# One decoder layer on one core: the key projection folded into the query's weight, and the order of the projections rewritten

## Chip, cores and metric

The kernel runs on one core of a Trainium2 chip. The metric is the device time of one execution in microseconds (us), the median of several runs. Engines are called as in the profile: PE (TensorE matmuls), PEld (TensorE weight loads), DVE (VectorE), ACT (ScalarE), POOL (GpSimd), SP (SyncE, which here only issues DMAs).

## The reference

Three sublayers, each on the layer norm of x (4 batches of 512 rows, width 256, float32): a decaying sum with an input and an output projection, a cross attention on `ctx`, and a mixture of experts.

```python
x = x + tanh(conv(silu(ln(x) @ W_in.T + b_in)) @ W_out.T + b_out)     # conv runs over the 4 batches
Q  = ln(x) @ Wq.T + bq;  K = ctx @ Wk.T + bk;  V = ctx @ Wv.T + bv
w  = softmax(where(mask, -1e9, Q @ K.T / 16))
x  = x + w @ V
# feed forward on f = ln(x): one shared expert, and the best 2 of 8 routed experts with weights
x  = x + shared(f) + sum_over_the_top_2(weight * expert(f))
```

## The kernel before

The program is written engine by engine, with semaphores by hand, so the order on each engine is the order of the text. It has four stages.

**Projections (lines 943 to 1010 on PE).** `first_stage(t)` runs over the four batches t. On PE it holds, in this order: `turn` of the normalised rows xn0 (8 transposes, L936), the input product (4 float32 matmuls of 512 columns), `key(t+1)` (4 such matmuls), `query_turn(t-1)`, the output product (8 matmuls of 256 columns), `query(t-1)` (4 of 512) and `value(t+1)` (8 of 256). All of these matmuls carry line 929, the helper `sum_over`; each float32 matmul stands as two instructions in the trace. Ahead of the loop stand key(0) and value(0). ACT copies one half of each turned tile out of PSUM (L459, L443), makes the silu (L462), the tanh (L469) and adds the key and query biases (L454, L448); DVE copies the other half (L664, L660), forms the decaying sum h (L675) and z (L683), adds the value bias (L651), and computes the statistics and the normalised rows (L616 to L629); POOL raises the variance to the power -1/2 (`root`, L380) and adds the tanh to x (L387). xn1, the normalised rows for the query, is one buffer of four row tiles; the transposed keys kT take 128 x 4096 floats of the space that experts 4 to 7 get later.

**Attention (lines 1013 to 1062).** 16 row tiles g, two in flight: scores (query times kT, into bank g % 2), on DVE `softmax_front` (L710: scores plus mask fill, with the row maximum), on ACT exp (L485), on PE the turn of the probabilities and their product with v, on DVE `residual` (L727 to L732), `norm_moments` and `normalised` (L629 twice), on POOL one `root`. ACT's `fill` (L481) turns the mask bytes into -1e30 or 0.

**Routing and shared expert (lines 1064 to 1130, DVE from line 779).** PE runs `shared_up` and `shared_down` for four batches; DVE works out the routing and then the slot of each row; POOL sends the rows to their slots with 32 indirect DMAs (L411). The shared sums of batch 0 use banks 6 and 7 for all four row tiles, so PE waits for DVE (`s_x3`) between the second and the third (line 1114). DVE computes the table of tile experts (L853 to L856) ahead of the first shared sums. SP writes x into `sums` per batch (L317), waits for the last of the sent rows, loads six tiles of slots (L325) and then the experts' down weights: `ew_down` has 8 parts, of which 0 to 3 lie over the rows that POOL sends and 4 to 7 each over one batch of x. All of them are issued behind the slot loads:

```python
for r in range(RING):
    load(0, r)
for e in range(E // 2):
    load_down(sp, e)
for t in range(B - 1):
    sp.wait_ge(s_begun[t], 16)
    load_down(sp, E // 2 + t)
```

**Experts (lines 1136 to 1210).** 39 tiles of 128 slots. PE computes gate(0) and up(0), then waits for `s_x3` and for seven of the down weights (`pe.wait_ge(s_dn, 16 * (E - 1))`, line 1183), and goes through `step`: gate(i+1), the turn of tile i+2, the turn of the hidden tile, up(i+1), down(i). POOL adds each tile into `sums` (L420), and SP copies `sums` to the output at the end.

Of the kernel before, what the change touches and what calls it, by code (L numbers as in the profile page):

```python
# [9 lines left out]
ALU = mybir.AluOpType  # L10
# [3 lines left out]
P = 128  # L14
# [17 lines left out]
HEAD = 1  # L32
# [8 lines left out]
def decoder_layer(nc, a, out):  # L41
    ctx = ExitStack()
    with ctx:
# [68 lines left out]
        kT = kv[:, 0:DC * B * S].rearrange("p (c n) -> p c n", c=DC)  # L112
# [33 lines left out]
        xn0, xn1 = view(0, QT, D), view(1024, QT, D)  # L146
        xn0T, xn1T = view(2048, DC, S), view(3072, DC, S)
        u, h = view(4096, DC, S), view(5120, DC, S)
        z, th = view(6144, 2, 2, D), view(7168, 2, 2, D)

# [8 lines left out]
        with nc.sbuf_tensor("mask_fill", [P, 2, S], F32) as mask_fill:  # L159
# [14 lines left out]
        best = sb("best", [P, TOP_K, NT])  # L174
        first = sb("first", [P, NT])
# [34 lines left out]
        s_kp, s_k, s_vp, s_v, s_qp, s_q = (  # L210
            sem(n) for n in ("k_product", "k_made", "v_product", "v_made", "q_product", "q_made"))
# [53 lines left out]
        def _(sp):  # L265
# [6 lines left out]

            sp.dma_start(w1["w_k"], chunked(a["wkT"])).then_inc(s_w["w_k"], 16)
            context(0)
            rows_of(0)
            sp.dma_start(w1["w_v"], chunked(a["wvT"])).then_inc(s_w["w_v"], 16)
            sp.dma_start(w1["w_in"], chunked(a["w_inT"])).then_inc(s_w["w_in"], 16)
            context(1)
            sp.dma_start(w1["w_out"], chunked(a["w_outT"])).then_inc(s_w["w_out"], 16)
            rows_of(1)  # L280
            sp.dma_start(w1["w_q"], chunked(a["wqT"])).then_inc(s_w["w_q"], 16)
            for t in range(2, B):
                context(t)
                rows_of(t)
# [35 lines left out]
            for t in range(B - 1):  # L320
                begin_sums(t)

# [107 lines left out]
        def _(act):  # L430

            act.sem_inc(s_ey, 2)
            act.sem_inc(s_q, HEAD)
# [7 lines left out]
            def query_copies(t, at=0):  # L441
                act.wait_ge(s_x1T, 2 * t + 1)
                nc.scalar.activation(xn1T[:, 0, :], bank[at][:, :], ACT.Copy).then_inc(s_x1Ta, 1)  # L443

            def query_bias(t, at=4):
                for c in range(DC):
                    act.wait_ge(s_qp, 2 * t + c + 1)
                    nc.scalar.activation(qT_featT[t][:, c, :], bank[at + c][:, :], ACT.Identity,  # L448
                                         bias=bias_q[:, c:c + 1]).then_inc(s_q, 1)

            def key_bias(t):
                for c in range(DC):
                    act.wait_ge(s_kp, 2 * t + c + 1)
                    nc.scalar.activation(kT[:, c, bass.ds(t * S, S)], bank[4 + c][:, :], ACT.Identity,  # L454
                                         bias=bias_k[:, c:c + 1]).then_inc(s_k, 1)

            def first_stage(t, begun):
                act.wait_ge(s_x0T, 2 * t + 1)
                nc.scalar.activation(xn0T[:, 0, :], bank[0][:, :], ACT.Copy).then_inc(s_x0Ta, 1)  # L459
# [3 lines left out]
                if t + 1 < B:  # L463
                    key_bias(t + 1)
                if begun:
                    query_copies(t - 1)
# [3 lines left out]
                if begun:  # L470
                    query_bias(t - 1)

            key_bias(0)
            first_stage(0, False)
# [27 lines left out]
            query_copies(B - 1, at=2)  # L502
# [102 lines left out]
        def _(dve):  # L605
# [28 lines left out]

            dve.wait_ge(s_x[0], 16)
# [3 lines left out]
            norm_apply(batch_tiles(x, 0), batch_tiles(xn0, 0), mv0, rs0, s_rs0, 0, s_xn0)  # L639
            dve.wait_ge(s_gamma, 1)  # L640
            nc.vector.tensor_scalar(decay[:, :], gamma[:, :], -1.0, 1.0, ALU.mult, ALU.add).then_inc(s_decay, 1)
            dve.wait_ge(s_w["w_out"], 16)
# [5 lines left out]
            dve.wait_ge(s_small, 16 * SMALL)  # L648
            def value(t, half):
                dve.wait_ge(s_vp, 2 * t + half + 1)  # L650
                nc.vector.tensor_tensor(v[:, bass.ds(t * QT + 2 * half, 2), :],  # L651
                                        bank[2 + half][:, :].rearrange("p (a d) -> p a d", a=2),
                                        over_two(bias_v), ALU.add).then_inc(s_v, 1)

            def query_norm(t):
                norm_apply(batch_tiles(x, t), batch_tiles(xn1, 0), mv1, rs1, s_rs1, t, s_xn1)

            def query_copies(t, at=0):
                dve.wait_ge(s_x1T, 2 * t + 2)
                nc.vector.tensor_copy(xn1T[:, 1, :], bank[at + 1][:, :]).then_inc(s_x1Tv, 1)  # L660

            def first_stage(t, begun, more):
                dve.wait_ge(s_x0T, 2 * t + 2)
                nc.vector.tensor_copy(xn0T[:, 1, :], bank[1][:, :]).then_inc(s_x0Tv, 1)  # L664
                if begun:
                    query_norm(t - 1)
# [578 lines left out]
```

## Time and profile before

| | us |
|---|---|
| runs shown (3) | 477.62, 478.29, 479.37; median 478.29 |
| the profiled execution's own time | 477.77 |
| its span, first to last instruction | 476.0 |
| PE / DVE / ACT / POOL busy | 436.1 / 215.9 / 155.4 / 129.6 |
| mean granted TensorE clock | 0.975 of full |

The span is what the trace shows; 1.8 us of the execution's own time lie around it. Busy time is a sum over instructions, and an engine's share is an average over stages with different limits.

### The profile page before, as it was taken

The page shows a single profiled execution, that of the slowest core. Times are in us where ns is not written, and L with a number is a line of the kernel's source. Part 1 is how long each engine was busy: PE and PEld are TensorE (multiplying, and loading weights), DVE is VectorE, ACT ScalarE, POOL GpSimd, SP SyncE. Part 2 cuts the span into 40 slices and gives each one's busy share as a digit, 9 for nine tenths or more (in the row PEclk, how much of TensorE's full clock was granted, in tenths as well). Part 3 has the DMA queues.
Part 4 walks back from the last instruction along what each step waited for, and adds up shares of the span by engine and source line. Part 5 has one row for each costly group of instructions (what it writes and reads, how often), then busy time and mean ns, then how long its engine had stood idle before and what let it go on. Part 6 is the DMA issues. An engine that isn't in the chain of part 4 may idle for free.

```text
span 476.0 us, 6469 instructions
## 1 busy us (share of the span) xinstructions
PE 436.1 (92%) x1978; PEld 337.6 (71%) x1979; DVE 215.9 (45%) x519; ACT 155.4 (33%) x294; POOL 129.6 (27%) x125
## 2 busy tenths in 40 slices
PE   4979999989999999799996999999999999999970
PEld 1564665556777777687884888888888888888850
DVE  2644656538767658474572353233323323323310
ACT  1422232456555545234250332222222223222210
POOL 2121212201101010687710142232233223223230
PEclk9997999999999999999998899999999999999995
DMA  7999022000000045324368133233332323323225
GB/s 236 395 331 280 6 83 99 11 11 13 12 17 17 2 136 217 113 78 145 127 191 286 28 57 55 44 55 50 52 55 45 55 50 49 55 45 55 26 30 187
DMA packets 37460, 45.23 MB, mean 95 GB/s; under 512 B 3360, under 2 KB 30752, under 8 KB 37408
## 3 DMA queue, kind: packets, MB, share of 16 engines
q1 hardware_dynamic: 29440, 35.34, 23.1%
q0 software_dynamic: 7152, 9.34, 11.9%
q10 hardware_dynamic: 848, 0.28, 0.3%
q8 instruction: 12, 0.20, 0.2%
q14 instruction: 8, 0.07, 0.0%
HBM read 28.24 MB, written 18.82 MB: 99 GB/s over the span
## 4 chain that ended last, share of the span: by engine, by line
PE 58%; issue 19%; POOL 9%; DVE 5%; DMA 3%; ACT 2%; SPq 2%; POOLq 1%; DVEq 0%
PE bank L929 51%; POOL slot_in L411 8%; PE bank L1163 4%; DMA ew_down<-in_down_w 2%; PE bank L1142 2%; DMA early<-in_ctxT 1%; SPq L261 1%; PE bank L936 1%; DVE st L616 1%; DVE work L664 1%; ACT L538 1%; POOL rs L380 1%; POOL x L387 1%; SPq L325 1%; DMA slot_in<-rows_all,slot 1%
## 5 line engine op out<-in xcount | busy, mean ns | idle before, releaser
L420 POOL DMA_INDIRECT sums<-work x39 | 62.0, 1589 | 163.3 <-ACT work L580 160.9
L903 DVE COPY work<-bank 128x512 f32<-128x512 f32 x39 | 27.0, 691 | 110.1 <-PE bank L1163 110.1
L929 PE MATMUL bank<-ew_high,row_high 128*128 x156 | 72.6, 466 | 4.4 <-issue 4.4
L929 PE MATMUL bank<-ew_down,work 128*128 x312 | 73.8, 379 | 0.9 <-DVE work L903 0.9
L929 PEld LDWEIGHTS bank<-ew_down,work 128*128 128x128 f32 x312 | 59.0, 189 | 10.6 <-issue 1.1
L929 PE MATMUL bank<-ew_high,row_rest 128*128 x156 | 62.3, 400 | 0.0
L929 PE MATMUL bank<-ew_rest,row_high 128*128 x156 | 62.2, 399 | 0.0
L580 ACT ACTIVATE work<-bank,work 128x256 f32<-128x256 f32 x39 | 18.5, 474 | 116.8 <-PE bank L929 116.8
L380 POOL TENSOR_TENSOR rs<-mv,minus_half 128x1 f32<-128x1 f32 (+1 forms) x24 | 16.8, 701 | 114.5 <-DVE mv L624 114.5
L411 POOL DMA_INDIRECT slot_in<-rows_all,slot x32 | 37.9, 1184 | 27.3 <-DVE rows_all L848 17.8
L929 PE MATMUL bank<-work,early 128*128 128x512 f32 x64 | 32.0, 646 | 6.1 <-DVE work L664 5.2
L929 PEld LDWEIGHTS bank<-ew_high,row_high 128*128 128x128 f32 x156 | 29.9, 192 | 9.4 <-issue 4.9
L573 ACT ACTIVATE work<-bank 128x512 f32<-128x512 f32 x39 | 23.3, 598 | 38.7 <-PE bank L929 38.7
L899 DVE TENSOR_TENSOR work<-work,bank 128x512 f32<-128x512 f32 x39 | 26.8, 687 | 19.6 <-PE bank L929 19.6
L929 PEld LDWEIGHTS bank<-ew_high,row_rest 128*128 128x128 f32 x156 | 29.7, 191 | 7.0
L929 PEld LDWEIGHTS bank<-ew_rest,row_high 128*128 128x128 f32 x156 | 30.0, 192 | 4.6
L929 PE MATMUL bank<-ew_gu,work 128*128 128x256 f32 x128 | 31.5, 389 | 0.5 <-ACT work L490 0.2
L1091 PE MATMUL bank<-sh_down,work 128*128 128x256 f32 x128 | 29.2, 383 | 2.5 <-DVE x L787 2.4
L929 PE MATMUL bank<-ew_gu,qT_featT 128*128 128x512 f32 x64 | 29.9, 593 | 0.0
L1091 PEld LDWEIGHTS bank<-sh_down,work 128*128 128x128 f32 x128 | 23.8, 190 | 7.1 <-DVE x L787 2.8
L929 PE MATMUL bank<-feat_high,sh_high 128*128 128x512 f32 x64 | 26.4, 413 | 1.2 <-DVE work L781 1.0
L929 PEld LDWEIGHTS bank<-work,early 128*128 128x128 f32 x64 | 12.8, 207 | 20.5 <-issue 17.2
(129 smaller groups left out, 645.7 us busy)
## 6 DMA issues: line engine op xcount, KB each, us to landing
slot_in<-pad_row SPq DMA_DIRECT2D x1, 5031.0 KB, 26.3
work<-slot_in SPq DMA_DIRECT2D x39, 129.0 KB, 2.1
ew_gu<-in_gate_w SPq DMA_DIRECT2D x8, 512.0 KB, 7.5
ew_gu<-in_up_w SPq DMA_DIRECT2D x8, 512.0 KB, 9.0
ew_down<-in_down_w SPq DMA_DIRECT2D x8, 512.0 KB, 7.4
x<-in_x SPq DMA_DIRECT2D x4, 512.0 KB, 8.3
sums<-x SPq DMA_DIRECT2D x4, 512.0 KB, 3.4
ctx_late<-in_ctxT SPq DMA_DIRECT2D x3, 512.0 KB, 8.7
```

The costliest lines, as they stand in the source:

```text
L261: eng.dma_start(ew_down[:, e, :].rearrange("p (c n) -> p c n", c=IC), chunked(a["down_w"][e])).then_inc(s_dn if e < E - 1 else s_dn_last, 16)
L380: nc.gpsimd.tensor_tensor(rs[:, 0:m], mv[:, :, 1], minus_half[:, 0:m], ALU.pow).then_inc(s_rs, 1)
L411: nc.gpsimd.indirect_dma_start(out=slot_in, out_offset=bass.IndirectOffsetOnAxis(ap=slot[:, k, n:n + 1], axis=0), in_=rows[:, n, :], in_of ...
L420: nc.gpsimd.indirect_dma_start(out=sums, out_offset=bass.IndirectOffsetOnAxis(ap=slot_row[r][:, D:D + 1].bitcast(I32), axis=0), in_=ex_y[: ...
L573: nc.scalar.activation(ex_act[:, par, :], bank[1 + par][:, :], ACT.Silu).then_inc(s_eact, 1)
L580: nc.scalar.activation(ex_y[:, par, :], bank[6 + par][:, 0:D], ACT.Copy, scale=slot_row[r][:, D + 1:D + 2]).then_inc(s_ey, 1)
L899: tt(ex_hid[:, par, :], ex_act[:, par, :], bank[3 + par][:, :], ALU.mult).then_inc(s_ehid, 1)
L903: nc.vector.tensor_copy(ex_hidT, bank[5][:, :].rearrange("p (a b) -> p a b", a=IC)).then_inc(s_ehTc, 1)
L929: ins = mm(dst, lhsT, rhs, start=(n == 0), stop=(n == len(pairs) - 1))
L1091: ins = mm(bank[down_bank(t, q)][:, 0:D], cols(sh_hid, i, q), sh_down[:, i, :], start=(i == 0), stop=(i == IC - 1))
L1142: ins = nc.tensor.transpose(bank[0][:, c * P:(c + 1) * P], slot_row[r][:, c * P:(c + 1) * P], ident[:, :])
L1163: ins = nc.tensor.transpose(bank[5][:, c * P:(c + 1) * P], ex_hid[:, par, c * P:(c + 1) * P], ident[:, :])
```

## The change

The scores are rewritten: with M = Wq'Wk, Q K' = xn (M ctx' ) + (Wk' bq)·ctx + xn·(Wq' bk) + bq·bk. The key projection disappears; `ctxT` itself is the moving operand of the scores, and the query's weight becomes `w_qk` = M with the bias `a_c`. The last two terms are one constant for each row of scores; `constant(g)` computes it on DVE for each of the 16 row tiles (a product of two SBUF tiles with a sum), and ACT's `fill` adds it to the mask fill as a bias. M and the constants are made at the start on PE from the two weights, turned by 8 transposes. xn1 is kept for all batches in the place of kT.

Further edits: x of batch 0 is loaded first and the DMAs stand in another order; `bk_spread` on DVE waits for all five small loads ahead of the first normalisation; the two halves of `value` stand around the input product, in banks 4 and 5; the second statistics are taken in two halves; batch 0 of the shared expert uses banks 4 and 5 for its last two row tiles, so that the wait between them goes, and `shared_up(1, 0)` and `(1, 1)` wait for the sums instead; DVE's table of tile experts moves behind the shared sums; SP issues `load_down(4 + t)` right after x of batch t has been written, for t below 3, with a wait on that write; PE's wait on the down weights moves to just ahead of the first `down`.

```diff
-            sp.dma_start(w1["w_k"], ...); context(0); rows_of(0); w_v; w_in; context(1); w_out; rows_of(1); w_q
+            rows_of(0); w_k; w_q; w_in; context(0); w_v; w_out, then per batch rows_of(t); context(t)
...
             for t in range(B - 1):
                 begin_sums(t)
+                sp.wait_ge(s_begun[t], 16)
+                load_down(sp, E // 2 + t)
...
-            for t in range(B - 1):
-                sp.wait_ge(s_begun[t], 16)
-                load_down(sp, E // 2 + t)
...
             def fill(pair, par):
+                g = 2 * pair + par
                 act.wait_ge(s_mt[par], 16 * pair + 16)
-                nc.scalar.activation(mask_fill[:, par, :], mask_tile[:, par, :], ACT.Copy, scale=MASKED).then_inc(s_fill, 1)
+                act.wait_ge(s_c, g + 1)
+                nc.scalar.activation(mask_fill[:, par, :], mask_tile[:, par, :], ACT.Identity, scale=MASKED,
+                                     bias=row_const[:, g:g + 1]).then_inc(s_fill, 1)
...
+            def constant(g):
+                dve.wait_ge(s_xn1, g // QT + 1)
+                if g >= QT:
+                    dve.wait_ge(s_c, g - QT + 1)
+                nc.vector.tensor_tensor_reduce(products[:, g % QT], xn1[:, g, :], bk_wq, 1.0, a_c[:, DC:DC + 1], ALU.mult, ALU.add,
+                                               row_const[:, g:g + 1]).then_inc(s_c, 1)
...
+            dve.wait_ge(s_small, 16 * SMALL)
+            nc.vector.tensor_copy(bk_spread, bias_k.unsqueeze(2).to_broadcast([P, DC, P])).then_inc(s_spread, 1)
+            first_norm(0)
+            dve.wait_ge(s_wT, 1)
+            nc.vector.tensor_copy(wk_plain, bank[4][:, :].rearrange("p (c n) -> p c n", c=DC)).then_inc(s_wkp, 1)
...
+            for t in range(1, B):            # DVE
+                copy_turned(xn0T[:, 1, :], 1, s_x0T, 2 * t + 2, s_x0Tv)
+                query_norm(t - 1)
+                value(t + 1, 0), statistics of x(t + 1), sum_h(t, 0), moments, sum_h(t, 1)      (t + 1 < B)
+                first_norm(t + 1), value(t + 1, 1)                                              (t + 1 < B)
+                copy_turned(xn1T[:, 1, :], 1, s_x1T, 2 * t, s_x1Tv)
+                sum_z(t)
+                second_stats(t)
+            for g in range(QT):
+                constant(g)
...
                 normalised(pair, par, steady)
+                if 2 * pair + par + QT < NT:
+                    constant(2 * pair + par + QT)
...
+            query_norm(B - 1)
             softmax_front(0, 0, None)
-            query_norm(B - 1)
...
+            feat_split(1)
+            for q in range(QT):
+                shared_sum(0, q)
             then(tt(tile_past[:, :, :], upto[0:1, :, NT].unsqueeze(1).to_broadcast([1, SLOT_TILES, E]),
...
-            for q in range(2):
-                shared_sum(0, q)
-            feat_split(1)
-            for q in range(2, QT):
-                shared_sum(0, q)
...
+            for at, w in ((4, "w_k"), (5, "w_q")):       # PE, the start: 4 transposes for each weight
+                pe.wait_ge(s_w[w], 16)
...
+            first_turn(0)
+            pe.wait_ge(s_wkp, 1)
+            pe.wait_ge(s_wqp, 1)
+            for m in range(DC):
+                ins = sum_over(bank[6][:, m * D:(m + 1) * D], [(cols(wq_plain, c, m), wk_plain[:, c, :]) for c in range(DC)])
+            ins.then_inc(s_fold, 1)
+            pe.wait_ge(s_spread, 1)
+            sum_over(bank[7][:, 0:D], [(bk_spread[:, c, :], wq_plain[:, c, :]) for c in range(DC)])
+            for m in range(DC):
+                sum_over(bank[7][:, D + m:D + m + 1], [(cols(wk_plain, c, m), bias_q[:, c:c + 1]) for c in range(DC)])
+            sum_over(bank[7][:, D + DC:D + DC + 1], [(bk_spread[:, c, :], bias_q[:, c:c + 1]) for c in range(DC)]).then_inc(s_fold, 1)
...
+            input_product(0); value(0, 0); value(0, 1); out_product(0); value(1, 0); value(1, 1)
             for t in range(1, B):
-                first_stage(t, True)
+                first_turn(t)
+                if t + 1 < B:
+                    value(t + 1, 0)
+                input_product(t)
+                if t + 1 < B:
+                    value(t + 1, 1)
+                query_turn(t - 1)
+                out_product(t)
+                query(t - 1)
...
-                sum_over(bank[g % 2][:, :], [(cols(qT_featT[b], c, q), kT[:, c, b * S:(b + 1) * S]) for c in range(DC)]).then_inc(s_sc, 1)
+                sum_over(bank[g % 2][:, :], [(cols(qT_featT[b], c, q), ctxT[b][:, c, :]) for c in range(DC)]).then_inc(s_sc, 1)
...
+                if t == 1 and i < 2:
+                    pe.wait_ge(s_x3, 3 + i)
...
-                if q < 2 or t == 0:
-                    return 6 + q % 2
-                return 2 + q if t == B - 1 else q - 2
+                if q < 2:
+                    return 6 + q
+                return 2 + q if t in (0, B - 1) else q - 2
...
             pe.wait_ge(s_x3, NT)
-            pe.wait_ge(s_dn, 16 * (E - 1))
...
+                if first:
+                    pe.wait_ge(s_dn, 16 * (E - 1))
                 down(i, par, e)
```

The lines of the loops on DVE and PE and of the DMA order are condensed here to their calls.

## Rows read from the trace of the kernel before

**Rows 1.** The page, part 1: busy time and share of each engine.

```profile
PE 436.1 (92%) x1978; PEld 337.6 (71%) x1979; DVE 215.9 (45%) x519; ACT 155.4 (33%) x294; POOL 129.6 (27%) x125
```

**Rows 2.** Windows by stage: start:end, length, busy by engine, clock, DMA share, GB/s.

```profile
32.95:57.71 24.76, 22.09 (x73) 13.44 (x73) 14.11 (x44) 6.46 (x10) 4.56 (x4) 0.86 0.58 171
57.71:77.73 20.02, 19.19 (x73) 12.32 (x72) 11.86 (x34) 6.46 (x10) 4.55 (x4) 1.00 0.15 53
77.73:91.83 14.10, 12.58 (x50) 7.84 (x49) 6.66 (x13) 4.40 (x7) 3.54 (x3) 1.00 0.25 84
91.83:172.67 80.84, 77.84 (x360) 54.65 (x358) 53.78 (x186) 44.30 (x101) 9.26 (x17) 1.00 0.04 12
172.67:251.95 79.28, 75.72 (x339) 61.72 (x339) 46.95 (x86) 30.65 (x35) 38.44 (x33) 1.00 0.47 160
251.95:259.42 7.47, 3.04 (x15) 2.15 (x14) 1.54 (x3) 0.98 (x2) 0.00 (x0) 0.87 0.90 316
```

**Rows 3.** Windows of two stretches in which PE ran at the lower clock.

```profile
36.70:42.60 5.90, 5.88 (x7) 2.48 (x8) 3.76 (x14) 0.69 (x1) 0.00 (x0) 0.51 1.09 274
259.40:264.30 4.90, 4.88 (x15) 4.00 (x16) 0.64 (x2) 0.87 (x2) 0.00 (x0) 0.50 0.33 107
```

**Rows 4.** Timeline of PE in batch 2: turn, input, key and value products.

```profile
57.71 1.04 PE L936 MATMUL bank<-ident,work 128*128 128x128 f32 x8
59.57 3.67 PE L929 MATMUL bank<-work,early 128*128 128x512 f32 x8 [0.83 <-DVE work L664]
63.08 3.60 PE L929 MATMUL bank<-ctx_late,early 128*128 128x512 f32 x8
74.28 3.62 PE L929 MATMUL bank<-early,ctx_late 128*128 128x256 f32 x16
```

**Rows 5.** Timeline of the start: small loads, first normalisation, a root beside two sums.

```profile
11.88 0.20 ACT L440 ACTIVATE gamma<-columns 128x2 f32<-128x2 f32 x1 [6.38 <-DMA router<-in_routerT]
13.44 1.38 DVE L629 TENSOR_SCALAR work<-x,mv,rs 128x256 f32<-128x256 f32 x4 [1.24 <-POOL rs L380]
20.99 0.75 DVE L675 SCALAR_TENSOR_TENSOR work<-work,decay 128x512 f32<-128x512 f32 x1 [1.59 <-ACT work L462]
22.31 1.02 POOL L380 TENSOR_TENSOR rs<-mv,minus_half 128x4 f32<-128x4 f32 x1 [8.90 <-DVE mv L624]
22.61 0.75 DVE L675 SCALAR_TENSOR_TENSOR work<-work,decay 128x512 f32<-128x512 f32 x1 [0.38 <-ACT work L462]
```

**Rows 6.** DVE groups by shape in the attention (95 to 170 us): busy, mean ns, idle before.

```profile
L727 DVE SCALAR_TENSOR_TENSOR work<-bank,row_inv,x 128x256 f32<-128x256 f32 x15 | 7.3, 484 | 20.8 <-PE bank L929 20.8
L710 DVE DVE_READ_ACCUMULATOR2_ANT top<- 128x1 f32 x15 | 2.1, 142 | 0.0
```

**Rows 7.** Waits from 120 to 165 us: total us, times, longest.

```profile
DVE work L727 <- PE bank L929: 13.6, 10, 1.4
```

**Rows 8.** Timeline: a router product, then PE's stall and DVE's wait in the shared expert.

```profile
116.98 0.51 PE L929 MATMUL bank<-router,work 128*128 128x8 f32 x4
...
193.20 3.72 PE L1091 MATMUL bank<-sh_down,work 128*128 128x256 f32 x16 [2.40 <-DVE x L787]
...
217.92 0.24 DVE L848 COPY rows_all<-weight 128x8 f32<-128x8 f32 x1 [5.50 <-DMA slot_in<-rows_all,slot]
```

**Rows 9.** Timeline around the first expert tile: the issues of SP and PE's work.

```profile
241.37 2.72 SPq L325 DMA_DIRECT2D work<-slot_in  x6
244.13 7.42 SPq L261 DMA_DIRECT2D ew_down<-in_down_w  x7
244.68 0.38 PE L1142 MATMUL bank<-ident,work 128*128 128x128 f32 x2
...
259.42 0.79 PE L929 MATMUL bank<-ew_high,row_high 128*128 x1 [4.44 <-issue]
```

**Rows 10.** The chain of waits in order of time: start, us, what.

```profile
238.83 2.46 DMA slot_in<-rows_all,slot
...
249.86 8.34 DMA ew_down<-in_down_w
```

More of the change, by code:

```diff
@@ L31 @@
 EPS = 1e-5
-HEAD = 1
 SMALL = 5
@@ L448, in query_bias, with silu_u @@
                     nc.scalar.activation(qT_featT[t][:, c, :], bank[at + c][:, :], ACT.Identity,
[L449 to L459, printed above, removed]
+                                         bias=a_c[:, c:c + 1]).then_inc(s_q, 1)
+            def silu_u(t):
                 for c in range(DC):
@@ L658, in query_copies @@
[L658 to L666, printed above, removed]
+            for c in range(DC):
+                sum_h(0, c)
+            value(0, 0)
@@ new lines, in _ @@
+            value(0, 1)
+            dve.wait_ge(s_x[1], 16)
+            norm_stats(batch_tiles(x, 1), st0, s_st0)
+            dve.wait_ge(s_st0, 2)
+            norm_moments(QT, st0, mv0, s_mv0, s_ve0, 1)
+            sum_z(0)
+            first_norm(1)
+            value(1, 0)
+            value(1, 1)
+            second_stats(0)
+            for t in range(1, B):
+                more = t + 1 < B
+                copy_turned(xn0T[:, 1, :], 1, s_x0T, 2 * t + 2, s_x0Tv)
+                query_norm(t - 1)
@@ L987, in key, with query @@
-            def key(t):
-                pe.wait_ge(s_ctx[t], 16)
-                for m in range(DC):
-                    sum_over(bank[4 + m][:, :], [(cols(w1["w_k"], c, m), ctxT[t][:, c, :]) for c in range(DC)]).then_inc(s_kp, 1)
-            def query_turn(t, at=0):
-                pe.wait_ge(s_xn1, t + 1)
-                turn(xn1, s_x1T, at)
-            def query(t, k_next, at=4):
+            def query(t, at=2):
                 pe.wait_ge(s_x1Ta, t + 1)
                 pe.wait_ge(s_x1Tv, t + 1)
-                pe.wait_ge(s_k, k_next)
@@ L1000, in query @@
                 for m in range(DC):
[L1001 to L1010 removed]
+                    sum_over(bank[at + m][:, :], [(cols(w_qk, c, m), xn1T[:, c, :]) for c in range(DC)]).then_inc(s_qp, 1)
@@ new lines, in _ @@
+            pe.wait_ge(s_w["w_in"], 16)
+            input_product(0)
+            pe.wait_ge(s_ctx[0], 16)
+            pe.wait_ge(s_w["w_v"], 16)
+            value(0, 0)
+            value(0, 1)
+            pe.wait_ge(s_wo, DC)
+            pe.wait_ge(s_m, 1)
+            pe.wait_ge(s_ac, 1)
+            out_product(0)
+            pe.wait_ge(s_ctx[1], 16)
+            value(1, 0)
+            value(1, 1)
+            for t in range(1, B):
+                first_turn(t)
+                if t + 1 < B:
+                    pe.wait_ge(s_ctx[t + 1], 16)
+                    value(t + 1, 0)
+                input_product(t)
[4 more added lines that the diff above has]
+                query(t - 1)
@@ L1182, in _, with step @@
             pe.wait_ge(s_x3, NT)
-            pe.wait_ge(s_dn, 16 * (E - 1))
-            def step(j, r, last):
+            def step(j, r, last, first=False):
                 i = RING * j + r
```

213 lines of the change are left out of this document (108 added, 105 removed).

## The prediction

> **What bounds the kernel now.** The engine shares come first [rows 1]: PE is busy for 92% of the span and the next engine for 45%, so on the whole PE is the bound, and work taken off PE counts if PE stays fed. The stages differ, so the windows by stage come next [rows 2]. In the projections of batches 1 and 2, PE works 22.1 of 24.8 us and 19.2 of 20.0 us; batch 1 is longer than batch 2 although it holds the same products. The clock tells why: for 5.9 us of batch 1 it stood at 0.51 of full, the 1.2 GHz level [rows 3], after PE had waited for the first normalised rows and their copies. In the attention PE is busy for 77.8 of 80.8 us, in the routing and shared expert for 75.7 of 79.3. Then come 7.5 us in which PE works 3.0: it stood 4.44 us ahead of the first gate of the loop [rows 9] and then ran 4.9 us at 0.50 [rows 3]. The chain of waits names what ended that stall: the experts' down weights, 8.34 us of DMA that ended at 258.2 [rows 10], issued behind the slot tiles, which wait for the last row that POOL sends [rows 9, 10]. So the change touches three places that bound the time: PE's list in the projections, PE's wait for DVE in the shared expert (2.40 us, [rows 8]) and the DMA chain ahead of the experts.
>
> **The start.** The key projections of batches 0 and 1 and their biases go; the fold comes. DVE's first normalisation now stands behind a wait for all five small loads. The last of them landed at 11.88 [rows 5]. x stands first in the queue instead of third; it let the normalisation run at 13.44 from the third place [rows 5], so it isn't late from the first. I take 11.9, plus an estimate of 0.3 for the spread copy and 1.38 for the normalisation [rows 5]: rows ready at 13.6. What is queued behind that wait on DVE is the whole start; PE, having turned the two weights (8 transposes, about a turn of 1.04 [rows 4], beside the loads, so at no cost), waits for it, and starts at the lower clock. PE's list from 13.6, at full clock: turn 0.9; fold, 4 float32 matmuls of 256 columns at 3.62 / 8 = 0.45 each [rows 4], so 1.8; two more of 256, 0.9; six matmuls of one column, for which the nearest row is the router's two of 8 columns in 0.51 [rows 8], so 1.5; then input product, value(0), output product and value(1), each 3.44 (a 512-column group lasts 3.60 by the row and overlaps the next by some 0.15, [rows 4]), 13.8. That is 18.9. The lower clock lasted 4.9 and 5.9 us in two cases [rows 3] and loses half: 2.7. So the first turn of batch 1 begins at 35.2; before, it began at 32.95 [rows 2]: **+2.2**. The copies of the two weights out of PSUM lie beside the turn and the small loads; they cost nothing unless DVE comes late, and then PE waits one copy.
>
> The one-column products can be priced by a page. The Trainium skill (TensorE: Matmul & The Clock Gate, section "Wait — 56ns, not 53.3ns?") says that the spacing of small matmuls has a floor of about 25 ns; by an estimate from that page twelve instructions would be 0.3 us and the sum 1.2 us lower. The router's row, at about 0.13 us for each of its four, disagrees with so low a price here, and stands.
>
> **Batches 1 to 3.** Without the key and with half a value product behind the turn, PE's list in batches 1 and 2 is two turns (0.9 each), input, value, output and query, four groups of 3.44: 15.5 us. The gap of 0.83 behind the turn [rows 4] is filled by the half value, the gap between input and output by the other half and the query's turn. I followed the other engines with the durations of before: z, tanh, the addition on POOL, statistics, root and normalisation end some 10 us after the output product starts, and the query's turn needs them 14 us after it, so there is slack. Batch 1 alone has DVE late: second_stats(0) now stands ahead of the copy that the input product waits for, behind two value sums; I estimate 1.1. No long wait of PE is left, so the clock stays up. Batch 1: 16.6 against 24.76, **-8.2**; batch 2: 15.5 against 20.02, **-4.5** [rows 2]. Batch 3 had no key and no value, and stays at 14.1 [rows 2].
>
> **Attention.** Matmuls are the same in number and shape. DVE gets 16 constants. None of that shape is in the trace; the nearest rows are the residual's operation on 256 columns, 0.484, and the accumulator's read, 0.142 [rows 6]: I take 0.62 and bound it by 0.5 and twice, 1.25. In each tile DVE waited 1.36 us (13.6 / 10) for PE's product just where the constant comes [rows 7], so even 1.25 is covered; uncovered it would cost 12 x 0.62 = 7.4. The first four stand ahead of the last query normalisation, where they take the place of the first softmax front, which moves behind it. Two early tiles have less room on DVE (the shared weights' split is there); **+0.2**, between 0 and 1. Fill gets a wait for a constant made four tiles ahead, and a bias; ACT works 44 of 81 us [rows 2], so nothing waits.
>
> One rule speaks against the constants. With DVE on two SBUF tiles and POOL's root (1.02) due in the same moment, what would the root lose? The rows show such a meeting: a root from 22.31 for 1.02, and a sum of two SBUF tiles that began at 22.61 and lasted 0.75, as the one at 20.99 did with POOL idle [rows 5]. So I put 0. The Trainium skill (SBUF — State Buffer, section "Who interferes with whom") has the second of such a pair block until the first ends; by that rule the root would come after a constant or all four, and the attention would begin 0.6 to 1.0 us later. The trace disagrees.
>
> **Shared expert.** The wait of 2.40 us goes [rows 8], and shared_up(1, 0) now waits for the third sum of batch 0, which by the order on DVE is there as the fourth product ends: PE is 2.1 us earlier. But POOL's sending isn't: DVE stood 5.50 us until 217.92 for the first half of the sent rows [rows 8], and the sums and products behind it would come 1 us late for an earlier PE; and the turn of the first slot tile (244.68) needs a slot load issued at 241.37 [rows 9], whose data, by the 2.5 us that a send took to land [rows 10], is there near 243.7. So 2.1 shrinks to **-0.8**; the ends are -2.1 (the sending follows) and +1 (the moved down weights, on the same DMA engines, slow the sending, or stand ahead of the slot loads in SP's queue).
>
> **The experts' start.** SP waits for the write of x of each batch, then issues one load: three of seven loads are gone from behind the slots. The six slot tiles and seven loads, some 4.4 MB, were moved from 241.4 to 258.2 [rows 9, 10], so four loads with the slots, 2.9 MB, are there near 252.3. PE's wait moves behind gate(0), up(0), gate(1), two turns and up(1), to about 257: 4 to 5 us of slack. So the stall of 4.44 and the half of 4.9 us at the lower clock go: **-6.9**; if the loads are as late as before, PE still does gate(1) and up(1) ahead of its wait, -2.5. Behind that, tiles and output are the same work.
>
> **Sum.** 2.2 - 8.2 - 4.5 + 0.2 - 0.8 - 6.9 = -18.0. The profiled execution took 477.77, so 459.8; the median of the runs shown is 478.29, 0.5 more, and I say **460**.
>
> **Rivals.**
> *The wait for the down weights stays in part.* For it: SP's loads still queue behind the slots. Against: three are gone and PE's need is 2.5 us of work later. -2.5 instead of -6.9: 464.5. Chance 0.09.
> *The sending or the slot loads get slower* through loads on the same DMA engines between 198 and 241 us: PE would stall at the first slot turn for some 3 us and lose the clock again, 2.5: with +0.8 given back 466. Against: DMA shares of 0.47 in that stage [rows 2]. Chance 0.08.
> *The start is worse*: the small loads land 3 us later, or the low clock lasts on through the narrow products: +3, 463. Chance 0.07.
> *Slower than before: DVE becomes the attention's bound.* Place: the twelve constants in the loop. They decide the pace from 1.36 us each; the change is lost from 1.36 + 18/12 = 2.9 us, and at 3.1 the time is 480.7. For it: the operation is unseen in this shape. Against: 0.62 from rows. Chance 0.02.
> *The change does nothing to the bound*, because something else feeds PE at the old pace (the transfers of x and ctx): 478. Against: batch 2's row at 0.15 of DMA [rows 2]. Chance 0.02.
> The forecast has 0.72.
>
> **Range.** The best of all terms (start +0.5, expert start as taken, shared -2.1, DVE not late in batch 1) gives 456, the forecast's other bounds with either of the middle rivals 466. About 0.5%, 2.4 us, is what a measurement can tell here. Faster 0.96, same 0.02, slower 0.02.
>
> **What would show it.** Right: scores(0) near 81, with batch 2 at 15.5 between first turns; no long idle ahead of the second gate, clock near 1 there; attention tiles at their old spacing with a shorter wait of DVE on PE; PE no wait at the fourth shared product. Wrong: a wait of PE on `s_x0T` copies in each batch, on a constant, on a slot load, or on `s_dn`; a low clock after 20 us.

## The result and the profile after

The changed kernel takes 460.9 us (median of four runs, 460.03 to 461.23) where the kernel before takes 477.96 (four runs, 476.29 to 479.37): a ratio of 0.9642, 95% interval 0.9607 to 0.9677. The profiled execution took 461.21, its span is 459.4 and the mean granted clock 0.988; before it was 477.77, 476.0 and 0.975.

The windows by stage come first again. Columns: length, busy time of each engine with its count, granted clock, DMA share, GB/s. The stages are cut at the same instructions as in [rows 2]: the first turn of batches 1, 2 and 3, the first scores, the routing, the first gate.

```profile
core 0: us, PE busy (x) PEld busy (x) DVE busy (x) ACT busy (x) POOL busy (x), PEclk, DMA share, GB/s
0.00:35.28 35.28, 23.16 (x96) 18.21 (x97) 16.06 (x42) 7.09 (x10) 7.24 (x25) 1.00 0.97 312
35.28:52.09 16.81, 15.82 (x64) 10.75 (x65) 13.45 (x39) 4.52 (x7) 4.94 (x4) 1.00 0.98 285
52.09:67.62 15.53, 15.53 (x66) 10.78 (x65) 12.10 (x36) 5.09 (x8) 4.55 (x4) 1.00 0.23 77
67.62:81.71 14.09, 12.57 (x49) 7.84 (x48) 7.61 (x20) 4.99 (x8) 3.55 (x3) 1.00 0.00 0
81.71:162.60 80.89, 77.92 (x360) 54.57 (x358) 59.56 (x216) 46.06 (x101) 9.53 (x17) 1.00 0.04 12
162.60:241.87 79.27, 76.06 (x339) 61.60 (x339) 46.89 (x86) 30.65 (x35) 39.45 (x33) 1.00 0.53 176
241.87:459.40 217.53, 201.91 (x1013) 170.53 (x1011) 69.69 (x121) 54.48 (x120) 61.99 (x39) 0.97 0.35 61
```

The start is 2.33 us longer, batch 1 is 7.95 and batch 2 4.49 shorter. In batch 2 PE is busy for the whole stage: its list alone now sets the pace. Batch 3 (14.09), attention (80.89) and the routing with the shared expert (79.27) are as long as before to 0.05. From the first gate to the end 6.5 us are gone. The sum is -16.6, as the spans say, 459.4 against 476.0. Both stretches of [rows 3] at the 1.2 GHz level are gone.

Next, PE at the start (timeline: start, duration, instructions, and in brackets the idle time ahead with what ended it), with the normalisation of batch 1 on DVE and the addition on POOL beside it:

```profile
13.85 1.97 PE L975 MATMUL bank<-ident,work 128*128 128x128 f32 x8 [2.81 <-DVE work L637]
15.61 3.20 PE L968 MATMUL bank<-early 128*128 128x256 f32 x8
18.64 1.03 PE L968 MATMUL bank<-early,work 128*128 128x256 f32 x4
19.51 0.95 PE L968 MATMUL bank<-columns,early 128*128 128x1 f32 x8
20.32 0.58 PE L968 MATMUL bank<-columns,work 128*128 128x1 f32 x4
20.77 3.68 PE L968 MATMUL bank<-work,early 128*128 128x512 f32 x8
...
31.89 2.54 POOL L394 TENSOR_TENSOR x<-work,x 128x512 f32<-128x512 f32 x2 [0.23 <-ACT work L465]
32.00 3.23 DVE L637 TENSOR_SCALAR work<-x,mv,rs 128x256 f32<-128x256 f32 x4
...
35.28 1.09 PE L975 MATMUL bank<-ident,work 128*128 128x128 f32 x8 [0.48 <-DVE work L637]
...
39.09 1.10 PE L968 MATMUL bank<-work,early 128*128 128x512 f32 x2 [0.99 <-DVE work L657]
```

What to see: PE waits 2.81 us for DVE's first normalisation, then turns and folds; the twelve products of one column begin at 19.51 and the next product at 20.77, 1.26 us later. The last two rows are PE's only waits in batch 1, 0.48 for its normalised rows and 0.99 for a copy on DVE (the last row is cut off by its window, and shows 2 of 8).

In the shared expert and ahead of the experts (timeline: DVE, then PE, then SP's queue):

```profile
195.70 0.18 DVE L890 COPY rows_all<-weight 128x8 f32<-128x8 f32 x1 [3.37 <-DMA slot_in<-rows_all,slot]
...
207.80 0.18 DVE L890 COPY rows_all<-weight 128x8 f32<-128x8 f32 x1 [6.74 <-DMA slot_in<-rows_all,slot]
...
196.51 7.38 PE L1150 MATMUL bank<-sh_down,work 128*128 128x256 f32 x32 [1.08 <-DVE work L823]
...
234.55 0.44 PE L1199 MATMUL bank<-ident,work 128*128 128x128 f32 x2 [0.94 <-DMA work<-slot_in]
...
190.16 0.37 SPq L271 DMA_DIRECT2D ew_down<-in_down_w  x1
...
212.34 0.37 SPq L271 DMA_DIRECT2D ew_down<-in_down_w  x1
...
225.76 0.37 SPq L271 DMA_DIRECT2D ew_down<-in_down_w  x1
232.44 2.71 SPq L335 DMA_DIRECT2D work<-slot_in  x6
235.20 2.08 SPq L271 DMA_DIRECT2D ew_down<-in_down_w  x4
```

The 2.40 us of [rows 8] are gone, but PE now waits 1.08 and 0.94 elsewhere. DVE's waits for sent rows, of which one was 5.50 [rows 8], are 3.37 and 6.74. Three down weights go out ahead of the slot tiles and four behind them (seven behind in [rows 9]); PE has no wait between the first gate and the first down product, where it stood 4.44 us [rows 9].

### The profile page after: what moved, and what is told of

The parts are those of the page before. It is cut to its first block, busy times and chain, and to the rows that moved or that the text cites. A ratio compares the mean times of both kernels' runs of the same rounds, so it can differ in the third digit from the quotient of the medians.

```text
span 459.4 us, 6487 instructions
## 1 busy us (share of the span) xinstructions
PE 423.0 (92%) x1978; PEld 334.3 (73%) x1979; DVE 225.4 (49%) x555; ACT 152.9 (33%) x288; POOL 131.2 (29%) x125
## 4 chain that ended last, share of the span: by engine, by line
PE 58%; issue 19%; POOL 9%; DVE 5%; DMA 3%; ACT 2%; POOLq 1%; ACTq 0%; DVEq 0%; SPq 0%
PE bank L968 50%; POOL slot_in L418 8%; PE bank L1220 4%; DMA router<-in_routerT 2%; PE bank L1199 2%; PE bank L1150 2%; PE bank L975 1%; DVE work L637 1%; DMA slot_in<-rows_all,slot 1%; POOL rs L387 1%; ACT L546 1%; DVE st L624 0%; DVE work L823 0%; DMA work<-slot_in 0%; POOLq L42 0%
## 5 line engine op out<-in xcount | busy, mean ns | idle before, releaser
L418 POOL DMA_INDIRECT slot_in<-rows_all,slot x32 | 38.9, 1216 | 27.3 <-DVE rows_all L890 17.9
L968 PE MATMUL bank<-work,early 128*128 128x512 f32 x64 | 29.1, 597 | 2.7 <-DVE work L657 2.7
L968 PEld LDWEIGHTS bank<-ew_gu,work 128*128 128x128 f32 x128 | 23.2, 190 | 4.2 <-ACT work L498 1.3
L968 PE MATMUL bank<-feat_high,sh_rest 128*128 128x512 f32 x64 | 25.3, 396 | 0.0
```

The costliest lines, as they stand in the source:

```text
L418: nc.gpsimd.indirect_dma_start(out=slot_in, out_offset=bass.IndirectOffsetOnAxis(ap=slot[:, k, n:n + 1], axis=0), in_=rows[:, n, :], in_of ...
L968: ins = mm(dst, lhsT, rhs, start=(n == 0), stop=(n == len(pairs) - 1))
```

## The experiments

Each kernel is the changed one with the edit shown, but for one that is the kernel before with an edit. They were timed in three groups, each on one chip with the kernel before beside it. It took 476.19 us (median) beside `value_twice`, `loads_late`, `wait_early` and `both_undone`, 475.57 beside `banks_undone`, `before_filled`, `const_x5` and `small_later`, and 478.23 beside `columns_later`, `const_x2` and `all_three`; the ratios are against these. The changed kernel itself was not timed again; its 460.9 is from the section above.

**Is PE's list what the projections cost?** `value_twice` computes each value product twice, with the same result.

```diff
+                for again in range(2):
                     for q in (2 * half, 2 * half + 1):
                         ins = sum_over(...)
```

> The changed kernel with every value product of PE done twice into the same banks, which puts back as much PE work per batch as the key projection was (3.44 us in each of four batches, 13.8 in all), on results that nobody waits for early. Theory, PE's list sets the pace of the projections: 12 to 14 us over the changed kernel, so 473 to 475. Rival, the chain over the other engines sets the pace and the key's work was only in the way of the clock: at most 5 over it, so 466 or less.

Measured: 471.95 us (471.51 to 472.96), ratio 0.9917 [0.9888, 0.9946]; span 470.2. The windows of batches 1 and 2:

```profile
40.95:59.92 18.97, 18.97 (x81) 13.81 (x80) 13.70 (x39) 4.51 (x7) 4.56 (x4) 1.00 0.47 166
59.92:78.90 18.98, 18.98 (x81) 13.82 (x80) 12.16 (x35) 5.09 (x8) 4.55 (x4) 1.00 0.17 62
```

Batch 2 is 18.98 against 15.53: one value product, 3.45 us, at its full price. Batch 1 grew by 2.16 only, because the added work also fills most of PE's wait for DVE, and the start, which holds two of the four products, by 5.67 instead of 6.9. The span grew by 10.8, so the time falls a little short of the theory's interval and far from the rival's. The projections are bound by PE's list; the key product that went was worth what it cost.

**Was the low clock in batch 1 a matter of PE standing still?** `before_filled` is the kernel before with three products more, their results unused, in the wait behind the turn of batch 1.

```diff
                 turn(xn0, s_x0T)
+                if t == 1:
+                    pe.wait_ge(s_z, 2)
+                    for again in range(3):
+                        mm(bank[6][:, :], cols(w1["w_k"], 0, 0), ctxT[1][:, 0, :], start=True, stop=True)
```

> The kernel before with three added float32 matmuls of 512 columns on PE, into a free bank, between the turn of batch 1 and the wait for its copies; their result is not used. Theory, the lower clock in batch 1 came from PE's wait there and cost some 2.9 us: 2 to 3 us under the kernel before, although work was added. Rival, the products were slow for another reason (weights or operands arriving late beside the DMAs): no gain, or a loss of up to 1.

Measured: 475.18 us (472.69 to 476.44), ratio 0.9981 [0.995, 1.0012]. Its rows for batch 1 and for the stretch that had the clock at 0.51 in [rows 3]:

```profile
32.48:54.41 21.93, 21.84 (x79) 13.42 (x80) 14.13 (x44) 6.47 (x10) 4.56 (x4) 1.00 0.70 201
36.00:43.00 7.00, 6.91 (x17) 3.10 (x17) 4.75 (x16) 2.06 (x3) 1.06 (x2) 1.00 1.10 258
```

With more work on PE, batch 1 is 21.93 us instead of 24.76 [rows 2], at a granted clock of 1.00. In this execution the gap and the low clock go together. But the theory's 2 to 3 us less didn't come: the median is 0.4 us less, inside the scatter of the kernel before (472.68 to 478.54 beside it). Nor does one execution show that the filling raised the clock, since the kernel before has a clock that differs from run to run without any edit: 0.974 to 0.977 in 11 of its 23 runs, 0.984 or 0.985 in five, which took 473.08 to 474.23 us. The trace of this document's kernel before, 477.77 us at 0.975, is one of the former kind, the profiled `before_filled`, 473.66 at 0.985, is like the latter. For the filling speaks that all its 12 runs have 0.979 to 0.986. Cause and size stay open.

**Which edit took the stall ahead of the experts?** `loads_late` puts the three moved down weights back behind the slot tiles (the first two places of the diff); `wait_early` puts PE's wait on them back to where it was (the last two); `both_undone` does both.

```diff
                 begin_sums(t)
-                sp.wait_ge(s_begun[t], 16)
-                load_down(sp, E // 2 + t)
...
                 load_down(sp, e)
+            for t in range(B - 1):
+                sp.wait_ge(s_begun[t], 16)
+                load_down(sp, E // 2 + t)
...
             pe.wait_ge(s_x3, NT)
+            pe.wait_ge(s_dn, 16 * (E - 1))
...
-                if first:
-                    pe.wait_ge(s_dn, 16 * (E - 1))
```

> The changed kernel with the three early down-weight loads put back behind the slot loads; PE's wait stays just ahead of the first down product. The seven loads should land near 249 by the pace of the kernel before; PE reaches its wait near 248. Theory, each of the two moves alone nearly covers the stall: 1 to 2 us over the changed kernel. Rival, the early issue is what brought the gain: 4 to 6 over it.

> The changed kernel with PE's wait on the seven down weights put back ahead of the loop; the three loads stay early. The last four loads should land near 243 to 245 and PE reaches its wait at 244.9. Theory, each move alone nearly covers the stall: 0 to 1 us over the changed kernel. Rival, the moved wait is what brought the gain: 3 to 6 over it.

> The changed kernel with both undone, the three loads behind the slots and PE's wait ahead of the loop. Theory: the stall is back with the lower clock behind it, 6.5 to 8 us over the changed kernel, more than the sum of the two single runs. Rival, the two gains add: no more than the sum of the two single runs.

Measured: 461.28 (460.87 to 461.53), 461.6 (460.99 to 463.19) and 467.24 us (466.73 to 468.49); ratios 0.9685 [0.9637, 0.9732], 0.9705 [0.9655, 0.9756], 0.9817 [0.9767, 0.9868]. PE behind the first gate, in `loads_late` and then in `both_undone`:

```profile
248.91 1.99 PE L969 MATMUL bank<-ew_down,work 128*128 x8 [1.22 <-DMA ew_down<-in_down_w]
250.55 0.58 PE L969 MATMUL bank<-ew_high,row_high 128*128 x1
250.97 0.39 PE L969 MATMUL bank<-ew_rest,row_high 128*128 x1
```

```profile
249.23 0.79 PE L969 MATMUL bank<-ew_high,row_high 128*128 x1 [5.18 <-DMA ew_down<-in_down_w]
249.82 0.63 PE L969 MATMUL bank<-ew_rest,row_high 128*128 x1
...
252.85 0.47 PE L969 MATMUL bank<-ew_high,row_high 128*128 x1
```

With both undone the stall is back, 5.18 us, and the products behind it last 0.63 instead of 0.39 to 0.40, as in the low-clock stretch of [rows 3]; from 252.85 on they have their old length. In `loads_late` the stall is 1.22 us, the products behind it are back at 0.39; in `wait_early` PE stands 0.72 us there. So each edit covers nearly all of it alone, and 6 us are not a sum of two gains: 467.24 against 461.28, timed side by side, and 461.28 is the changed kernel's time to 0.4. Two forecasts of size missed by a little: `loads_late` cost less than the 1 to 2 us of its theory, and `both_undone`, 6.0 over `loads_late` and 6.3 over 460.9, a little less than 6.5 to 8.

**What was the wait in the shared expert worth?** `banks_undone` puts batch 0's last two shared products back on banks 6 and 7 (6 + q % 2), with PE's wait for the sums.

```diff
-                return 2 + q if t in (0, B - 1) else q - 2
+                return 2 + q if t == B - 1 else q - 2
...
                 for q in range(2, QT):
+                    if t == 0:
+                        pe.wait_ge(s_x3, q - 1)
```

> The changed kernel with the shared expert's batch 0 back in banks 6 and 7 and PE's wait on the sums back between its row tiles; the waits of shared_up(1, 0) and (1, 1) go. Theory, POOL's sending of rows sets the end of this stage: within 0.7 us of the changed kernel, although PE stands some 2 us more there. Rival, PE's list sets it: 2 us over the changed kernel.

Measured: 460.65 us (459.89 to 463.08), ratio 0.9681 [0.9639, 0.9723]. PE there:

```profile
182.33 3.72 PE L1147 MATMUL bank<-sh_down,work 128*128 128x256 f32 x16 [2.26 <-DVE x L829]
```

The wait of [rows 8] is back with 2.26 us and costs nothing. Taking it away was worth nothing.

**Where does that gain go?** `columns_later` moves two column fills, for which DVE waits until rows have been sent, one and two places back.

```diff
-                    if t == 1 and i == 1:
+                    if t == 2 and i == 0:
+                        weight_column(1, 1)
+                    if t == 1 and i == 2:
                         weight_column(1, 0)
...
-                    if t == 1 and q == 1:
-                        weight_column(1, 1)
```

> The two column fills on DVE that wait for sent rows stand one or two products later in DVE's list. Theory (the shared expert's 2.1 us were lost because DVE stands in those waits of 3.4 and 6.7 us, and the sums and hidden products behind them come late for PE): DVE's two waits together under 2 us, PE's wait of 1.08 us ahead of the down product at 196 gone, the last shared product of PE 1 to 2 us earlier; but the slot loads wait for POOL's last send, so PE's wait at the first slot turn grows by as much and the first gate of the loop stays within 0.5 us: time within 1 us of the changed kernel's (459.9 to 461.9). Rival (DVE's waits are the whole loss): 1.5 to 2 us less, 459 and under.

Measured: 460.54 us (459.95 to 462.27), ratio 0.9654 [0.9617, 0.9692]. DVE's two waits and PE's 1.08 are gone from the waits. Besides two waits of 1.0 and 0.2 us early in the stage, which the kernel before has too, what is left to PE there is one row:

```profile
233.70 0.44 PE L1199 MATMUL bank<-ident,work 128*128 128x128 f32 x2 [2.19 <-DMA work<-slot_in]
```

The wait at the first slot turn grew from 0.94 to 2.19 while the time stayed: the theory. The slot loads go out when POOL's last send has landed, and the sends don't move with PE: the first stands 19.8 us behind the start of the stage in both kernels (182.39 - 162.60 and 192.44 - 172.67), and from it to the slot loads it was 48.93 us before (to 241.37) and is 50.05 now (to 232.44).

**Does a tile of the attention have room for the constant?** `const_x2` computes each of the twelve constants in the loop once more and `const_x5` four times more (the diff is of this one), results unused.

```diff
+                dve.wait_ge(s_c, g + 1)
+                for again in range(4 if g >= QT else 0):
+                    nc.vector.tensor_tensor_reduce(products[:, g % QT], xn1[:, g, :], bk_wq, 1.0, ..., spare[:, :]).then_inc(s_extra, 1)
...
```

> The changed kernel with each of the twelve row constants in the attention loop made five times in a row (four results go to a spare tile). One costs DVE about 0.43 to 0.5 us; DVE still waits about 1 us per tile for PE. Theory, the constant lies in DVE's wait: the four more (about 2 us) cost only what is over 1 us, 10 to 14 us over the changed kernel in all. Rival, it lies on the path already: 22 to 25 over it.

> One more constant of the same operands in each of the twelve attention tiles, the result unused. At 0.53 us each, as the run with four more showed, and with some 1 us of DVE's waiting left in a tile. Theory (covered): within 0.7 us of the changed kernel. Rival (DVE's wait for PE isn't slack, because the softmax front is late too): 12 x 0.53 = 6 us over it, or a half of that where every second tile is late: 3 us.

Measured: `const_x5` 477.63 us (474.99 to 478.19), ratio 1.0014 [0.9983, 1.0045], span 475.6, 16.2 above the changed kernel's; `const_x2` 461.46 us (461.03 to 461.79), ratio 0.9668 [0.9621, 0.9715], span 459.4, the same. DVE's wait for PE's product from 110 to 155 us in the changed kernel, then in `const_x2`; then PE in `const_x5`:

```profile
DVE work L767 <- PE bank L968: 9.9, 10, 1.4
```

```profile
DVE work L776 <- PE bank L977: 4.5, 9, 1.4
```

```profile
112.56 0.44 PE L1100 MATMUL bank<-ident,work 128*128 128x128 f32 x2 [2.73 <-DVE work L640]
```

One constant more takes DVE's wait from about 0.99 to 0.5 us a tile and nothing from the time; four more use it up and PE waits for DVE. A constant costs 0.53 us of DVE in `const_x5`, from one start to the next, so four are 2.12 and the 0.99 of room leaves 1.13 for each of twelve tiles, 13.6 us. 16.2 were measured, above the theory's interval and below the rival's. The spacing of DVE's residuals in the two traces (L767 in the changed kernel, L776 here) shows where the other 2.6 are: it grows by 1.2 us in each of nine tiles, but by 1.81, 2.24 and 1.36 in the first three, where the changed kernel's DVE waits only 0.34, nothing and 0.78 for PE. The early tiles with the shared weights' split have next to no room.

**Two improvements.** `small_later` has DVE's spread copy and ACT's sigmoid wait for the small loads only behind the first normalisation and the copies of its turn. `all_three` adds the later column fills and puts the first slot turn behind half of the last shared down products (the last two places of the diff; DVE's part of that turn moves with it, behind two sums).

```diff
-            dve.wait_ge(s_small, 16 * SMALL)
-            nc.vector.tensor_copy(bk_spread, ...)
             first_norm(0)
...
             copy_turned(xn0T[:, 1, :], 1, s_x0T, 2, s_x0Tv)
+            dve.wait_ge(s_small, 16 * SMALL)
+            nc.vector.tensor_copy(bk_spread, ...)
...
-                if t == B - 1:
-                    rows_turn(0, 0, False)
...
+                if t == B - 1:
+                    rows_turn(0, 0, False)
                 for q in range(2, QT):
                     shared_down(t, q, range(IC))
```

> The changed kernel with the wait for the five small loads moved behind the first normalisation on DVE and behind the two first copies on ACT. Theory, that wait sets the start of PE's list, then the query weight (turned at 11.0) does: the first turn at 11.0 instead of 13.85, 2 to 3 us under the changed kernel. Rival, the loads of the weights or the lower clock set it anyway: less than 1 under it.

> Three edits together: DVE's and ACT's waits for the small loads behind the first normalisation and its copies; the column fills later as in the run before; the turn of the first slot tile behind the first two shared down products of batch 3 on PE. Theory (the sending ends the stage; what PE lacks there is other work while the slots come): the start gives 2 to 3 us as it did alone, and the later turn takes the remaining wait of about 1 us: 3 to 4.5 us under the changed kernel, 456.4 to 457.9 where that is 460.9. Rival (the pieces overlap, since PE has to wait for the weights of the experts in any order): no more than the start's own 2 to 3 us.

Measured: `small_later` 457.85 us (456.29 to 458.09), ratio 0.9609 [0.957, 0.9647], 2.8 under `banks_undone` beside it; `all_three` 455.88 us (454.6 to 456.26), ratio 0.9547 [0.9511, 0.9583], 4.7 under `columns_later` beside it, where the theory had 3 to 4.5 under the changed kernel. The first turn in `small_later`, then PE ahead of the experts in `all_three`:

```profile
11.02 1.91 PE L975 MATMUL bank<-ident,work 128*128 128x128 f32 x8
12.73 2.06 PE L968 MATMUL bank<-early 128*128 128x256 f32 x8
```

```profile
232.12 0.38 PE L1200 MATMUL bank<-ident,work 128*128 128x128 f32 x2
232.34 3.62 PE L1151 MATMUL bank<-sh_down,work 128*128 128x256 f32 x16
235.79 0.38 PE L1200 MATMUL bank<-ident,work 128*128 128x128 f32 x2
242.61 0.69 PE L969 MATMUL bank<-ew_down,work 128*128 x2 [0.18 <-DMA ew_down<-in_down_w]
```

The first turn comes 2.83 us earlier and has no wait ahead of it. In `all_three` the slot turn, now 3.6 us of PE's work later, waits for nothing, and only 0.18 us is left at the down weights: here the gain that the shared expert had lost does arrive: from shared_up(1, 0) to the first gate PE takes 55.64 us (180.29 to 235.93), 58.02 in the changed kernel (183.85 to 241.87). This is the fastest version of the case, by 4.5% under the kernel before.

## Why the prediction was right, and where it wasn't

The time forecast was 460 and 460.9 was measured; the terms, by stage:

| term | forecast | measured |
|---|---|---|
| start | +2.2 | +2.33 |
| batch 1 | -8.2 | -7.95 |
| batch 2 | -4.5 | -4.49 |
| attention | +0.2 | +0.05 |
| shared expert | -0.8 | 0.0 |
| experts' start | -6.9 | -6.5 |

The terms add up to -18.0 forecast and -16.6 measured, as the two profiled executions are apart; the medians are 17.1 apart.

**The start** is right in sum by errors that cancel. The rows were ready at 13.85 (13.6 forecast). From there to the input product the forecast had 7.8 us (turn 0.9, fold 1.8, two more 0.9, columns 1.5, lower clock 2.7); it took 6.92. The columns took 1.26. The turn and the fold did last longer than at full clock, 1.76 and 3.03 us from start to next start, 2.1 together; but the granted clock reads 1.00 there, so "starts at the lower clock" isn't what these rows show. The four groups with what follows them took 14.51 instead of 13.8, in which 0.48 is the wait for batch 1's normalisation that the forecast didn't have.

The one-column products are 0.11 us each by that row, near the router's 0.13 that was taken. The Trainium skill (TensorE: Matmul & The Clock Gate, section "Wait — 56ns, not 53.3ns?") has 25 ns as the floor of the spacing; the price here lies above it, and the 0.3 us worked out from it would have been 1 us short.

**Batches 1 and 2** went as worked out: PE's list, with one wait for DVE in batch 1 of 0.99 where 1.1 was estimated, and no stretch of low clock. `value_twice` shows that the list sets the pace. The changed kernel has no low clock in batch 1; that the shorter gap is the reason was not shown, as `before_filled` left it open. Of the 7.95 some 2.9 us, half of the 5.9 in [rows 3], is that clock, by this estimate; other runs of the kernel before had a higher mean clock and less to lose, so the size of this term depends in part on which run the forecast was worked out from.

**Attention** was covered, as `const_x2` shows with two constants in a tile. The operation came to 0.479 us and 0.083 for the read, groups by line; the sum is 0.56 where 0.62 was taken:

```profile
L682 DVE CUSTOM_DVE_ANT_0 work<-ew_gu,early,a_c 128x256 f32<-128x256 f32 x12 | 5.8, 479 | 0.0
L682 DVE DVE_READ_ACCUMULATOR2_ANT row_const<- 128x1 f32 x12 | 1.0, 83 | 0.0
```

But one step on the way was wrong in what it said. The forecast put 0 for the root beside the first constants and wrote "the trace disagrees" of a rule. The root did get longer (timeline of the attention's start):

```profile
82.57 0.49 DVE L682 CUSTOM_DVE_ANT_0 work<-ew_gu,early,a_c 128x256 f32<-128x256 f32 x1
82.66 1.27 POOL L387 TENSOR_TENSOR rs<-mv,minus_half 128x4 f32<-128x4 f32 x1 [1.48 <-DVE mv L632]
84.20 1.06 DVE L637 TENSOR_SCALAR ew_gu<-x,mv,rs 128x256 f32<-128x256 f32 x3
```

1.27 us instead of 1.02 [rows 5] (the last row is cut off by its window, and shows 3 of 4). It cost nothing, because the four constants, one every 0.41 us, kept DVE until 84.2 and the root ended at 83.93. The forecast took [rows 5] for the same meeting, but there the root began first and the sum behind it; here the constant began first. The changed kernel has one pair of operations, a sum and a root, in both orders (timeline of batches 1 and 2):

```profile
43.84 0.74 DVE L661 SCALAR_TENSOR_TENSOR work<-work,decay 128x512 f32<-128x512 f32 x1
44.01 1.44 POOL L387 TENSOR_TENSOR rs<-mv,minus_half 128x4 f32<-128x4 f32 x1 [4.55 <-DVE mv L632]
...
58.94 1.01 POOL L387 TENSOR_TENSOR rs<-mv,minus_half 128x4 f32<-128x4 f32 x1 [4.55 <-DVE mv L632]
59.05 0.75 DVE L661 SCALAR_TENSOR_TENSOR work<-work,decay 128x512 f32<-128x512 f32 x1 [0.19 <-ACT work L460]
```

The root behind the sum took 1.44 us, the root ahead of it 1.01. The normalisation of batch 1 above is a third case: it began 0.11 us behind POOL's additions of two tiles, and its four operations took 3.23 us, 1.38 with POOL idle [rows 5]; PE's 0.48 at 35.28 comes of that. The Trainium skill (SBUF — State Buffer, section "Who interferes with whom") has the second of such a pair block until the first ends. The trace agrees in part: what began second lost 0.25, 0.42 and 1.85 us in these three meetings, and nothing where a sum began behind a root. So the order of the two counts, and [rows 5] show only the order that costs nothing.

Neither the forecast nor a run asked whether the constants are needed. A term that is the same for a whole row of scores cancels in the softmax, so the sixteen could be left out, and with them the spread copy and, on PE at the start, the products at 18.64 and 20.32, which serve them alone: by the rows above 0.87 and 0.45 us, an estimate that no run tested.

**The shared expert** is the step that failed: -0.8 forecast, nothing measured. Both reasons were named, sums 1 us late for an earlier PE and slot loads that don't move with it, and both are there, 1.08 and 0.94. Another 0.6 went into PE's own products, two groups of down products and two of up, each 0.13 to 0.16 longer than before, with no wait in the rows. The error was to keep 0.8 of 2.1 after naming a chain (POOL's sends, slot loads, slot turn) that doesn't get shorter: PE reached shared_up(1, 0) 2.65 us earlier in the stage (183.85 - 162.60 against 196.57 - 172.67), and the first gate came at the same place. `banks_undone` and `columns_later` show it from both sides.

**The experts' start** came with 6.5 instead of 6.9, no stall and no low clock. The rival in which the wait stays in part didn't come to pass, and `loads_late` shows how wide the cover was: with the loads as late as before, the later wait alone leaves 1.22 us. The forecast put that case at -2.5, and by the runs it is about -6 (467.24 against 461.28). From `both_undone` to `loads_late` the stall fell from 5.18 to 1.22 us, 4.0 by the work put ahead of the wait. Behind so short a stall the clock stayed up, while in `both_undone` the slow products run from 249.23 to 252.85 and lose half of these 3.6 us, 1.8 by estimate: 5.8 together. The forecast's bound took 2.5 for the first part and left out the second.

**The other rivals.** No wait on a constant stands in PE's rows, and the last small load let DVE go on at 12.21 where 11.88 was taken. The slower sending is there in small: POOL's sends took 1216 ns on average where they took 1184 (groups by line), and first send to slot loads grew by 1.1 us, which is part of the shared expert's loss; whether the moved loads did that, no run separates.

## What to carry to other kernels

Work taken off the busiest engine is worth its full price only in a stage where that engine has no other wait; where the next event hangs on another queue's list (here POOL's sends and the loads behind them), put 0 until a row shows the chain moving too. When two edits each cover a stall, price the pair once. What a covered wait needs is other work of the waiting engine ahead of it: moving one turn behind 3.6 us of products, with the column fills later, gave the gain that removing a wait of 2.4 us hadn't (the turn was not moved alone).

## What the runs showed of the hardware that was not expected

PE's first products last nearly twice as long, though the granted clock there is 1.00: the 8 transposes 1.97 us at 13.85 and 1.04 in [rows 4], the 8 fold products 3.20 us where two times 1.03 would be expected from the four that follow. In `small_later`, where this turn starts 2.8 us earlier, it still takes 1.91 and the fold 2.06. The kernel before has it too: its first 24 products, two groups of the size that take 3.44 us each in [rows 4], last from 7.04 to 16.32, 9.3 us instead of 6.9. The rows don't say why. The transfers beside them can't be the whole reason: the window of the slow stretch and the one behind it, in which products last as elsewhere (8 of 512 columns in 3.68), have the same DMA share.

```profile
13.85:18.60 4.75, 4.75 (x16) 4.19 (x17) 1.31 (x3) 0.60 (x1) 0.00 (x0) 1.00 1.07 398
18.60:23.20 4.60, 4.60 (x23) 3.26 (x23) 1.01 (x4) 2.23 (x3) 0.00 (x0) 1.00 1.06 400
```

Where an operation of DVE and one of POOL met, the one that began first kept its time and the second lost some in three meetings: DVE's normalisation took 3.23 us behind POOL's additions against 1.38 alone, and a root 1.44 behind a sum and 1.27 behind a constant against 1.02. A sum that began behind a root lost nothing (0.75).
